# A router with its weights stationary in four column groups of TensorE, and its logits turned back by transposes

**Trace summary.** How to read it: one execution, slowest core, us unless ns; L and a number is a source line. 1 busy time by engine, 2 the same in 40 slices (tenths; PEclk the granted TensorE clock), 3 DMA queues, 4 the chain that set the end, 5 groups by cost and what they waited for, 6 DMA issues and landing times.

```text
span 527.7 us, 15802 instructions
## 1 busy us (share of the span) xinstructions
PE 488.8 (93%) x4314; PEld 446.3 (85%) x4315; DVE 347.9 (66%) x1526; ACT 265.1 (50%) x801; POOL 265.9 (50%) x299
## 2 busy tenths in 40 slices
PE   3789999999999999989999899999999999999940
PEld 1378888888888888989999789999999999999940
DVE  3175787888888899877566665545555547767745
ACT  0314464646464646456375446555555555555520
POOL 2000005656565756576557657776554555454440
PEclk9889999999999999999899999999999999999985
DMA  8996659686969571757768667878778799999638
GB/s 335 427 344 250 260 188 291 242 312 248 312 234 317 207 282 59 212 181 184 214 177 240 187 180 222 239 226 246 212 202 210 207 294 291 323 303 301 221 139 329
DMA packets 70961, 129.92 MB, mean 246 GB/s; under 512 B 10496, under 2 KB 38400, under 8 KB 66688
## 3 DMA queue, kind: packets, MB, share of 16 engines
q1 hardware_dynamic: 59088, 106.63, 63.6%
q0 software_dynamic: 8448, 17.45, 9.1%
q10 hardware_dynamic: 3376, 5.24, 2.7%
HBM read 98.21 MB, written 22.69 MB: 229 GB/s over the span
## 4 chain that ended last, share of the span: by engine, by line
PE 73%; DVE 14%; issue 4%; DMA 3%; ACT 2%; SPq 2%; DVEq 2%; POOL 0%; POOLq 0%
PE bank L685 19%; PE bank L699 19%; PE bank L582 16%; PE bank L569 7%; PE bank L549 5%; PE bank L675 3%; PE bank L523 2%; DVE adj_sb L1349 1%; DVEq L1334 1%; DMA adj_sb<-expert_out 1%; PE bank L515 1%; DVE stats L949 1%; DMA b_router_sb<-in_b_router 1%; DVE z_sb L1038 1%; DVE adj_sb L1338 1%
## 5 line engine op out<-in xcount | busy, mean ns | idle before, releaser
L466 POOL DMA_INDIRECT routed<-payload,slot x128 | 131.6, 1028 | 141.3 <-DVE slot L1131 99.0
L488 POOL DMA_INDIRECT expert_out<-adj_sb x136 | 130.2, 957 | 102.7 <-ACT adj_sb L868 79.9
L685 PE MATMUL bank<-w_sb,adj_sb 128*128 x1088 | 147.3, 279 | 0.0
L699 PE MATMUL bank<-adj_sb 128*128 128x128 f32 x1088 | 144.2, 276 | 0.0
L582 PEld LDWEIGHTS bank<-proj_sb,adj_sb 128*128 128x128 f32 x1024 | 125.6, 193 | 18.6 <-DVE proj_sb L1018 3.4
L685 PEld LDWEIGHTS bank<-w_sb,adj_sb 128*128 128x128 f32 x1088 | 133.0, 193 | 3.1 <-issue 0.4
L699 PEld LDWEIGHTS bank<-adj_sb 128*128 128x128 f32 x1088 | 133.0, 193 | 0.0
L582 PE MATMUL bank<-proj_sb,adj_sb 128*128 128x128 f32 x1024 | 128.2, 277 | 3.2 <-DVE proj_sb L1018 3.2
L868 ACT ACTIVATE adj_sb<-adj_sb 128x128 f32<-128x128 f32 x136 | 54.6, 402 | 121.7 <-DVE adj_sb L1338 118.4
L1349 DVE TENSOR_SCALAR adj_sb<-bank,adj_sb 128x128 f32<-128x128 f32 x272 | 82.6, 345 | 40.0 <-PE bank L699 36.9
L1338 DVE TENSOR_TENSOR adj_sb<-bank,b_sb 128x128 f32<-128x128 f32 x136 | 39.6, 291 | 67.0 <-PE bank L685 41.6
(11 more groups left out here) (122 smaller groups left out, 370.2 us busy)
## 6 DMA issues: line engine op xcount, KB each, us to landing
adj_sb<-in_w1b_t SPq DMA_DIRECT2D x136, 258.0 KB
adj_sb<-in_adj_t SPq DMA_DIRECT2D x32, 1024.0 KB, 6.7
adj_sb<-routed SPq DMA_DIRECT2D x136, 65.0 KB
adj_sb<-expert_out SPq DMA_DIRECT2D x14, 512.0 KB, 5.0
x<-in_x SPq DMA_DIRECT2D x8, 512.0 KB, 6.4
x_t_sb<-in_x_t SPq DMA_DIRECT2D x8, 512.0 KB, 5.1
x<-z_sb SPq DMA_DIRECT2D x8, 512.0 KB
out<-x ACTq DMA_DIRECT2D x7, 512.0 KB, 4.4
```

Source lines behind the costliest of these rows:

```text
L466: pool.indirect_dma_start(routed[:, :], bass.IndirectOffsetOnAxis(ap=slot[:, par, k, t:t + 1], axis=0), payload[:, par, k, t, :], None).th ...
L488: pool.indirect_dma_start(expert_out[:, :], bass.IndirectOffsetOnAxis(ap=dest[:, s:s + 1], axis=0), y_out[:, s, :], None).then_inc(returne ...
L685: m = pe.matmul(bank[6 + (c + 1) % 2][:, 0:D], h_t[:, (c + 1) % 2, j * P:(j + 1) * P], w2_sb[:, cols(col + j * D, D)], start=(j == 0), sto ...
L699: m = pe.matmul(bank[2 * (c % 2) + half][:, j * P:(j + 1) * P], w1[:, (c + 1) % R, n * P:(n + 1) * P], rt_t[:, (c + 1) % 2, :], start=True ...
```

**Starting point.**

| what | before |
|---|---|
| device time, median of 3 runs | 531.25 us (529.69 to 531.40) |
| profiled execution: its time / its span | 529.48 us / 527.7 us |
| TensorE busy, matmul | 488.8 us (93%) |
| TensorE busy, weight load | 446.3 us (85%) |
| VectorE / ScalarE / GpSimd busy | 347.9 / 265.1 / 265.9 us |
| mean granted clock | 0.974 |
| chain that ended last, by engine | PE 73%, DVE 14%, issue 4%, DMA 3%, ACT 2% |
| router matmuls (line 523) in that chain | 2% |

**Computes.**

```python
def gnn(x, adj, W_t, b_t, W_h, theta):
    norm = jnp.power(jnp.sum(adj, axis=-1) + 1e-06, -0.5)[..., None]
    f_hom = jnp.einsum('bnd,de->bne', x, theta) * norm
    f_hom = jnp.einsum('bnm,bmd->bnd', adj, f_hom) * norm
    f_het = jnp.einsum('bnd,de->bne', x, W_h)
    gate = jax.nn.sigmoid(jnp.einsum('bnd,de->bne', x, W_t) + b_t)
    return jax.nn.elu(gate * f_hom + (1.0 - gate) * f_het)

def ffn(x, Wg, bg, W1, b1, W2, b2):              # E = 8 experts, H = 512, K = 2
    gate_scores = jnp.einsum('bsd,ed->bse', x, Wg) + bg
    topk_scores, topk_idx = jax.lax.top_k(gate_scores, K)
    topk_probs = jax.nn.softmax(topk_scores, axis=-1)
    combine = jnp.sum(topk_probs[..., None] * jax.nn.one_hot(topk_idx, E), axis=-2)
    for e in range(E):
        h = jax.nn.relu(jnp.einsum('bsd,hd->bsh', x, W1[e]) + b1[e])
        out = out + combine[..., e:e + 1] * (jnp.einsum('bsh,dh->bsd', h, W2[e]) + b2[e])
    return out

x = x + gnn(layernorm(x), adj, ...)              # this is x1
x = x + ffn(layernorm(x), ...)
```

**Patch.** The router's weights get 24 columns of zeros (a group of 32) and stay stationary in each of four column groups; each group takes 256 tokens of the turned x1 as moving columns. ScalarE copies the 128 x 256 result to SBUF, and two transposes bring tokens back onto partitions, in another order of columns, which VectorE's first router operation reads. This replaces the router of batches 0 to 6; the router of the last batch is as before. In a step one block of the aggregation stands between matmuls and transposes, in the last step two.

```diff
-        w_raw = sb("w_raw", [P, GN + NE])
-        w_centred_sb = sb("w_centred_sb", [P, GN + NE])
+        w_raw = sb("w_raw", [P, GN + GP])
+        w_centred_sb = sb("w_centred_sb", [P, GN + GP])
...
+        gate_rows = sb("gate_rows", [P, QN])
...
-        gate_ps = bank[6][:, 0:T * NE]
+        gate_rows_ps, gate_ps = bank[6][:, 0:QN], bank[6][:, QN:2 * QN]
+        gate_of = gate_ps.rearrange("p (h j g) -> p j h g", h=QN // P, j=QT)[:, :, :, 0:NE]
...
+            pool.memset(w_raw[:, GN + NE:GN + GP], 0.0)
...
-            def router(b, to=gate_ps):
+            def router_rows(b):
+                pe.wait_ge(x1_t_ready, 2 * (b + 1))
+                for j in range(QT):
+                    m = pe.matmul(gate_rows_ps[j * GP:(j + 1) * GP, :], wg_group, x1_t[:, j * QN:(j + 1) * QN],
+                                  start=True, stop=True, skip_group_check=True)
+                m.then_inc(gate_rows_summed, 1)
+
+            def router(b):
+                pe.wait_ge(gate_rows_ready, b + 1)
+                for h in range(QN // P):
+                    m = pe.transpose(gate_ps[:, h * P:(h + 1) * P], gate_rows[:, h * P:(h + 1) * P], ident[:, :])
+                m.then_inc(gated, 1)
+
+            def last_router(b, to):
...
                 aggregate(b, par, 0, range(7, T))
+                router_rows(b - 1)
+                aggregate(b, par, 1, range(0, 2))
                 router(b - 1)
-                aggregate(b, par, 1, range(0, 6))
+                aggregate(b, par, 1, range(2, 6))
...
                 projected_next(3)
+                if prev:
+                    router_rows(b - 1)
                 aggregate(b, par, 0, range(7, T))
                 if prev:
                     router(b - 1)
...
+            def gate_rows_evac(b):
+                act.wait_ge(gate_rows_summed, b + 1)
+                act.activation(gate_rows[:, :], gate_rows_ps, ACT.Copy).then_inc(gate_rows_ready, 1)
...
                 turned_evac(b - 1)
+                gate_rows_evac(b - 1)
                 hom_evac(b, par, r, 0)
...
                 evac_next(3)
+                if prev:
+                    gate_rows_evac(b - 1)
                 hom_evac(b, par, r, 0)
...
-                link(dve.tensor_tensor(scores[:, :, :], gate_ps.rearrange("p (t e) -> p t e", t=T),
-                                       roots[:, 1 - par, VAR_X1, :].rearrange("p (t o) -> p t o", o=1).broadcast_to((P, T, NE)),
+                link(dve.tensor_tensor(scores[:, :, :].rearrange("p (j h) e -> p j h e", j=QT), gate_of,
+                                       roots[:, 1 - par, VAR_X1, :].rearrange("p (j h o) -> p j h o", j=QT, o=1
+                                                                              ).broadcast_to((P, QT, T // QT, NE)),
                                        ALU.mult))
```

More of the change, by code:

```diff
@@ L88, in sem @@
             return ctx.enter_context(nc.semaphore(name))
-        w_raw = sb("w_raw", [P, GN + NE])
-        w_centred_sb = sb("w_centred_sb", [P, GN + NE])
-        w_gnn_sb, wg_sb = w_centred_sb[:, 0:GN], w_centred_sb[:, GN:GN + NE]
+        w_raw = sb("w_raw", [P, GN + GP])
+        w_centred_sb = sb("w_centred_sb", [P, GN + GP])
+        w_gnn_sb, wg_sb, wg_group = w_centred_sb[:, 0:GN], w_centred_sb[:, GN:GN + NE], w_centred_sb[:, GN:GN + GP]
         b_gate_sb = sb("b_gate_sb", [P, D])
@@ L180, in build @@
         proj_ps = bank[4:6]
-        w_sum_ps = bank[7][:, 0:GN + NE]
-        gate_ps = bank[6][:, 0:T * NE]
+        w_sum_ps = bank[7][:, 0:GN + GP]
+        gate_rows_ps, gate_ps = bank[6][:, 0:QN], bank[6][:, QN:2 * QN]
+        gate_of = gate_ps.rearrange("p (h j g) -> p j h g", h=QN // P, j=QT)[:, :, :, 0:NE]
         deg_ps, deg_rows_ps = bank[7][:, 0:QN], bank[7][:, QN:2 * QN]
@@ L186, in build @@
         last_gate_ps = last_ps[:, 0:T * NE]
+        last_gate_of = last_gate_ps.rearrange("p (j h e) -> p j h e", j=QT, e=NE)
         last_rank_ps, last_total_ps = last_ps[:, 128:128 + T * NE], last_ps[:, 256:256 + NE]
@@ L209, in build @@
         x2n_ready = sem("x2n_ready")
+        gate_rows_summed, gate_rows_ready = sem("gate_rows_summed"), sem("gate_rows_ready")
         gated, scores_ready, gaps_ready = sem("gated"), sem("scores_ready"), sem("gaps_ready")
@@ L310, in _ @@
             load_rows(0, 0)
-            for dst, src in ((w_raw, weights), (b_gate_sb, b_gate), (b_router_sb, b_router)):
-                sp.dma_start(dst[:, :], src).then_inc(s_const, 16)
+            for dst, src in ((w_raw[:, 0:GN + NE], weights), (b_gate_sb[:, :], b_gate), (b_router_sb[:, :], b_router)):
+                sp.dma_start(dst, src).then_inc(s_const, 16)
             load_turned(0, 0)
@@ L713, in beside @@
                 if tau == 10:
-                    router(B - 1, last_gate_ps)
+                    last_router(B - 1, last_gate_ps)
                 if tau == 18:
@@ L1056, in residual, with router_scores @@
                                              ALU.add).then_inc(x1_ready, 1)
-            def router_scores(b, par, gate_ps=gate_ps):
+            def router_scores(b, par, gate_of=gate_of):
                 fresh()
                 dve.wait_ge(gated, b + 1)
-                link(dve.tensor_tensor(scores[:, :, :], gate_ps.rearrange("p (t e) -> p t e", t=T),
-                                       roots[:, 1 - par, VAR_X1, :].rearrange("p (t o) -> p t o", o=1).broadcast_to((P, T, NE)),
+                link(dve.tensor_tensor(scores[:, :, :].rearrange("p (j h) e -> p j h e", j=QT), gate_of,
+                                       roots[:, 1 - par, VAR_X1, :].rearrange("p (j h o) -> p j h o", j=QT, o=1
+                                                                              ).broadcast_to((P, QT, T // QT, NE)),
                                        ALU.mult))
@@ L1388, in beside @@
                 if tau == 12:
-                    router_scores(b, 1, last_gate_ps)
+                    router_scores(b, 1, last_gate_of)
                 if tau == 13:
```

**Estimate beforehand.** TensorE was taken to bound the steps: 1.71 - 0.45 - 0.22 = 1.04 us a batch, 0.94 with the fill. Six batches at 0.95 give 5.7 us, less some tenths of waits: 525.8 us, range 523.6 to 528.6.

**Effect.** The edit saved 0.66% of the run time.

| what | before | with the change |
|---|---|---|
| device time, median of 9 runs each | 531.25 us (529.69 to 532.65) | 527.76 us (525.37 to 529.36) |
| ratio, with its 95% interval | | 0.9934 [0.9913, 0.9955] |
| profiled execution: time / span | 529.48 / 527.7 us | 528.25 / 525.9 us |
| TensorE busy, matmul / weight load | 488.8 / 446.3 us | 485.4 / 437.5 us |
| ScalarE busy | 265.1 us | 267.3 us |

The account below looks back on a forecast made before the run.

Parts of the forecast that it names:

- TensorE bounds the steps: Second to sixth batch: TensorE has no visible idle time at full clock, so removed work shortens each step directly.
- The price of the new form: Router in TensorE's stream: 1.71 us removed, 0.45 and 0.22 added; net 1.04 us a batch, 0.94 with the fill.
- The edges: Column-group burst on TensorE: only the fill of one group beyond its 0.45 us body, perhaps 0.1 us.
- The copy by ScalarE hides behind a block of the aggregation: Between matmuls and transposes: about 0.43 us copy lands near 174.2, TensorE asks at about 174.3; waits 0.1 us or none.
- The rival: ScalarE hand-over 1.2 us late each batch, delaying aggregation copies: 8.4 us lost against 6.6 gained, 533.0 us; chance of slower 0.04.
- the small waits there: At the ScalarE hand-over before the transposes: some tenths of a us taken off the 5.7 us gain.
- Six batches count: Of seven batches with the new router, all but the last step's gain: 6 x 0.95 = 5.7 us.
- What TensorE gains there is waited away: Last step: a ScalarE and VectorE chain already holds TensorE 1.91 us and is not shortened, so no gain there.

**Why the prediction came out high on the gain.**

The main cause of the measured outcome: the router's share of TensorE's stream became 0.80 us shorter in each of five consecutive steps, which TensorE alone paces, and that is 4.0 us (132.81 us for five periods before, 128.80 after). What it lost was about 0.2 us at the start of the expert tiles (39.07 us from the last row sums before, 39.29 and 39.21 after). Together 3.8 us; the medians differ by 3.5 us, with an interval of roughly 2.4 to 4.6.

**TensorE bounds the steps: right.** It waits for nothing from 60 us to the last row sums in either profile, and with the new matmuls issued twice the period grew by the 0.43 us that the second burst holds the stream, from 25.76 to 26.19 us. With the change in the steps only the kernel took 527.42 us, as the whole change did with 527.76; with the change in the last step only it took 532.11 us, ratio 1.0014 [0.9993, 1.0035].

**The price of the new form, forecast as 0.95 us saved a batch: mis-sized, it is 0.80.** The terms read from like rows held: 0.43 us for a burst of eight records (0.45 forecast), 0.22 us for two transposes. The edges, which are what a burst costs beyond its body, were mis-sized: 0.10 us forecast and 0.26 measured. The first burst holds the stream 0.57 us and a second one right behind it 0.43, so its fill is 0.14 us; the projection ahead of it holds the stream 0.74 us where it held 0.65; the block behind holds 1.00 where 0.89 was usual. The old router had an edge of 0.09 us of its own, which is gone. So from the old router's 1.71 us it is 1.71 - 0.43 - 0.22 - 0.14 - 0.10 - 0.11 + 0.09 = 0.80. The forecast had taken its prices from long runs of one form, in which a change of form shows once in 64 records, and here it shows at both ends of eight. The Trainium skill says in "TensorEngine Tiling (Array Packing)", section "Key Properties", that a change of tiling mode, not only of tile, drains TensorE; the two slower neighbours fit that, though no run here separates a drain from another cost of the switch.

**The copy by ScalarE hides behind a block of the aggregation: right.** It took 0.38 us (0.43 estimated), ended 0.48 us before the transposes started, and TensorE waited for it in no batch. The rival, a hand-over through ScalarE that comes 1.2 us late in each batch, did not come true, and neither did the small waits there for which the forecast had taken about 0.25 us off the gain. That this allowance is about as large as the 0.2 us lost at the tiles is chance.

**Six batches count: the step of the prediction that failed. It is five.** The forecast saw that a chain of VectorE and ScalarE holds the expert tiles, and wrote off the last step alone. But VectorE's stream runs almost without a pause from the last row sums on (the longest was 0.23 us before and 0.22 after), through the step before the last as well, which for it also holds the tables of the expert tiles. From its copy of the row sums to the result for which ScalarE's last work ahead of the tiles waits it was 32.03 us before and 32.26 after. What TensorE saves anywhere behind those row sums it waits away: 0.22 us ahead of the rankings, 0.31 us ahead of a turning, and 2.79 instead of 1.91 us before the second tile. With the old router put back into the last step the distance to the second tile was 39.07 us, as before, though the step ahead of it had the new router. One batch fewer and 0.15 us less in each of the other five are 0.95 and 0.75 us of the 5.7 forecast, about equal parts: 5 x 0.80 = 4.0.

**"What TensorE gains there is waited away": nearly; it also cost 0.2 us.** In the last step the transposes stand behind two blocks of the aggregation, and the logits come later than from the old router. VectorE's scores start 30.23 us after the last row sums before, and 30.50 and 30.43 with the change. That this second chain is as long as VectorE's own became plain when 1.2 us were cut from VectorE's stream there (two of the three Newton rounds of a reciprocal root left out): it then waited 1.34 us for the transposes, and nothing moved. With the new column-group matmuls issued twice it waited 0.56 us for them, and the second tile came 39.77 us after the row sums, half a microsecond later than with the change. With the old router in that step the same cut brought the tiles 0.44 us forward.

**A low clock behind the longer wait: in one profile of five.** The first profile of the change shows a granted clock of 0.50, the 1.2 GHz level, from 229 to 232 us behind the 2.79 us wait, and the first tiles lose 1.2 us to it. A second profile of the same kernel, with the same wait, shows 1.00 there, as do three more kernels with that wait. So the wait alone does not bring the low clock. Whether it makes it likelier than the wait of 1.91 us did is not shown: none of three profiles with a wait of 1.92 us or less has it, which is too few to tell.

**Left open.** From the second to the last expert tile the profiles take between 268.8 and 271.9 us (269.8 before, 271.8 and 270.7 with the change, 271.9 with it in the steps only), and one profile of each kernel can't say whether the change has a part in it. The distance between the 3.8 us added up above and the 3.5 in the medians is well inside the interval.

**What to carry to other kernels.**

Price a short burst of another matmul form by its body and by both of its neighbours: here the body of a burst cost 0.43 us, near what a long run gives, and its edges 0.35 us more. Only 0.10 of that was forecast, and the gain of a batch was 0.80 us and not 0.95. Before a saving on the bounding engine is multiplied by the number of batches, look at the last batches by themselves: find the last point from which another engine runs without a pause to the next stage, and count only what lies ahead of it. And where a cut on a suspected chain moves nothing, look at what the freed engine waits for next; a second chain of the same length hides the first.

**What the runs showed of the hardware.**

- Four column groups, float32: a burst of 8 records (4 matmuls of 256 columns) holds the stream 0.57 us, one of 16 records 1.00 us, and 64 records 3.60 us. The full-width neighbours of such a burst each take about 0.10 us more than elsewhere, 0.74 instead of 0.65 us before it and 1.00 instead of 0.89 us behind it.
- A 128 x 128 stationary with 8 moving columns in float32 costs nearly as much stream as one with 128: 16 records in 1.71 us against 16 in 1.78 us. Making the narrow operand the stationary one is what the change earns from; the Trainium skill calls this the swap of stationary and streaming operand with column tiling ("TensorEngine Tiling (Array Packing)", section "When to Use Tiling").
- The granted clock behind a wait of TensorE of 2.79 us was 0.50 in one profile and 1.00 in four others. A drop seen in one profile is not yet a property of the kernel.
